# Turned maxima and outputs move from VectorE's ring of PSUM banks to the ring of the scores, read by ScalarE

## The diff under test

The turned maxima and the turned outputs take banks of `psB`, in the order in which ScalarE reads that ring (`ScoreBanks` numbers them), and ScalarE copies both to SBUF: the maxima to `max_rows`, the outputs with their sums to `out_y`. Once per half batch VectorE takes one reciprocal of the sums of all 16 heads and GpSimd multiplies, which writes `out_n`. VectorE keeps the maxima, the copies of turned batches and the additions of the projection. The steps "turn_batch" and "project" come three groups later in the plan.

```diff
-USES = ("max", "turn_max", "turn_out", "turn_batch", "project")
+USES = ("max", "turn_batch", "project")
...
+        if last and g == half + 4:
+            steps.append(("normalise", 0))
+        if project and g == 4:
+            steps.append(("normalise", 1))
-        if project and g in (3, 4):
-            steps.append(("turn_batch", g - 3))
-        if project and g in (5, 6):
-            steps.append(("project", g - 5))
+        if project and g in (6, 7):
+            steps.append(("turn_batch", g - 6))
+        if project and g in (8, 9):
+            steps.append(("project", g - 8))
...
+class ScoreBanks:
+    def __init__(self, rounds):
+        self.scores, self.maxima, self.outputs = {}, {}, {}
+        at = 0
+        for quad, plan in enumerate(rounds):
+            unit = 0
+            for step in plan:
+                if step[0] == "scores":
+                    for _ in range(2):
+                        self.scores[quad, unit] = at
+                        at, unit = at + 1, unit + 1
+                if step[0] == "turn_max":
+                    self.maxima[quad + step[1]] = at
+                    at += 1
+                if step[0] == "turn_out":
+                    self.outputs[quad - step[2], step[1]] = at
+                    at += 1
...
         last_plans[QUADS] = [("weigh", G - LATE + n, 1) for n in range(LATE)] + [
-                             ("turn_out", 1, 1),
+                             ("turn_out", 1, 1), ("normalise", 1),
                              ("turn_batch", 0), ("turn_batch", 1), ("project", 0), ("project", 1)]
...
 # GpSimd
+            def normalise(b, h):
+                pool.wait_ge(inverted, 2 * b + h + 1)
+                if b:
+                    pool.wait_ge(a_ready, turned_ready[b - 1])
+                pool.tensor_tensor(
+                    out_n[:, CT * h:CT * (h + 1), :].rearrange("p t (j d) -> p t j d", d=D),
+                    out_y[:, CT * h:CT * (h + 1), :, 0:D],
+                    inverse[:, CT * h:CT * (h + 1), :].unsqueeze(3).broadcast_to([P, CT, HEADS, D]),
+                    ALU.mult).then_inc(normalised, 1)
...
 # ScalarE
+            def copy_maxima(quad):
+                at = banks.maxima[quad]
+                act.wait_ge(b_ready, bank_free(at))
+                act.copy(max_rows[0:PARTS * QUAD * KB, quad % 2, :],
+                         psB[0:PARTS * QUAD * KB, at % SCORE_SLOTS, 0:P // 2].bitcast(BF16)).then_inc(b_read, 1)
+            def copy_turned(quad, h):
+                at, (batch, q) = banks.outputs[quad, h], divmod(quad, QUADS)
+                act.wait_ge(b_ready, bank_free(at))
+                if q == 0 and batch:
+                    act.wait_ge(normalised, 2 * (batch - 1) + h + 1)
+                act.copy(out_y[:, CT * h:CT * (h + 1), QUAD * q:QUAD * (q + 1), :],
+                         psB[:, at % SCORE_SLOTS, :].rearrange("p (t j w) -> p t j w", t=CT, j=QUAD)[:, :, :, 0:VW]
+                         ).then_inc(b_read, 1)
...
 # VectorE
+                    if kind == "normalise":
+                        h = step[1]
+                        dve.wait_ge(b_read, bank_read(banks.outputs[b * QUADS + QUADS - 1, h]))
+                        dve.reciprocal(inverse[:, CT * h:CT * (h + 1), :], out_y[:, CT * h:CT * (h + 1), :, D]
+                                       ).then_inc(inverted, 1)
-                    elif kind == "turn_max":
-                        dve.tensor_copy(max_rows[0:PARTS * QUAD * KB, (r + step[1]) % 2, :],
-                                        bank[0:PARTS * QUAD * KB, 0:P // 2].bitcast(BF16)).then_inc(a_free, 1)
-                    elif kind == "turn_out":
-                        _, h, back = step
-                        q = (r - back) % QUADS
-                        y = bank.rearrange("p (t j w) -> p t j w", t=CT, j=QUAD)
-                        dve.reciprocal(inverse[:, h, :, :], y[:, :, :, D]).then_inc(inverted, 1)
-                        dve.wait_ge(inverted, b * (2 * QUADS) + (2 * (r - back) + h + 1))
-                        dve.tensor_tensor(
-                            out_n[:, CT * h:CT * (h + 1), q * QUAD * D:(q + 1) * QUAD * D]
-                            .rearrange("p t (j d) -> p t j d", d=D),
-                            y[:, :, :, 0:D], inverse[:, h, :, :].unsqueeze(3).broadcast_to([P, CT, QUAD, D]),
-                            ALU.mult).then_inc(a_free, 1)
...
 # TensorE
                     elif kind == "turn_out":
                         _, h, back = step
                         pe.wait_ge(out_copied, b * (2 * QUADS) + (2 * (r - back) + h + 2))
+                        at = banks.outputs[b * QUADS + r - back, h]
+                        pe.wait_ge(b_read, bank_free(at))
                         for u in range(CT):
-                            mm = pe.transpose(bank[:, flat(u)], out_T[:, h, flat(u)], ident)
-                        mm.then_inc(a_ready, 1)
+                            mm = pe.transpose(psB[:, at % SCORE_SLOTS, flat(u)], out_T[:, h, flat(u)], ident)
+                        mm.then_inc(b_ready, 1)
```

More of the change, by code:

```diff
@@ L730, in _ @@
                 outputs(0, n)
-USES = ("max", "turn_max", "turn_out", "turn_batch", "project")
+USES = ("max", "turn_batch", "project")
+TURNS = ("turn_max", "turn_out")
 def uses(steps):
@@ L776, in blocks_of, with quad_steps @@
     return blocks, at
-def quad_steps(causal, previous, project, ahead):
+def quad_steps(causal, previous, project, ahead, last=False):
     lead = 0.38 if causal else 0.28
@@ L852, in ready, with slot @@
         return b * self.per_round + (self.base + self.start[r] + use)
[L854 to L862, removed]
+    def slot(self, b, r, use):
+        return self.ready(b, r, use) % MAX_SLOTS
+class ScoreBanks:
[15 more added lines that the diff above has]
+                    at += 1
 def attend(nc, outer, name, causal, X, next_norm, V, Q, K, qk_parts, stored, late_stores, loaded, w_out, bias_out,
@@ L894, in attend @@
         out_T = sb("out_T", [P, 2, CHUNK], F32)
-        inverse = sb("inverse", [P, 2, CT, QUAD], F32)
+        inverse = sb("inverse", [P, KB, HEADS], F32)
+        out_y = sb("out_y", [P, KB, HEADS, VW], F32)
         out_n = sb("out_n", [P, KB, C], F32)
@@ L909, in attend @@
         b_ready = sem("b_ready")
-        exp_done = sem("exp_done")
+        b_read = sem("b_read")
         masked = sem("masked")
@@ L919, in attend @@
         inverted = sem("inverted")
+        normalised = sem("normalised")
         x_stored = sem("x_stored")
@@ L933, in attend @@
         first_plan = first_steps(causal) + quad_steps(causal, False, False, 2)
-        round_plans = {r: quad_steps(causal, True, r == QUADS, 2) for r in range(1, QUADS + 1)}
-        last_plans = {r: quad_steps(causal, True, False, min(2, QUADS - 1 - r)) for r in range(1, QUADS)}
+        round_plans = {r: quad_steps(causal, True, r == QUADS, 2, r == QUADS - 1) for r in range(1, QUADS + 1)}
+        last_plans = {r: quad_steps(causal, True, False, min(2, QUADS - 1 - r), r == QUADS - 1) for r in range(1, QUADS)}
         last_plans[QUADS] = [("weigh", G - LATE + n, 1) for n in range(LATE)] + [
-                             ("turn_out", 1, 1),
+                             ("turn_out", 1, 1), ("normalise", 1),
                              ("turn_batch", 0), ("turn_batch", 1), ("project", 0), ("project", 1)]
@@ L942, in attend, with bank_free, bank_read @@
         end = Round(last_plans, uses(first_plan), PER_ROUND)
+        banks = ScoreBanks([first_plan] + [round_plans[r] for b in range(BATCH - 1) for r in range(1, QUADS + 1)]
+                           + [last_plans[r] for r in range(1, QUADS + 1)])
+        turned_ready = [middle.ready(b, QUADS, 0) + 1 + max(
+            n for n, step in enumerate(s for s in round_plans[QUADS] if s[0] in USES) if step[0] == "turn_batch")
+            for b in range(BATCH - 1)]
+        def bank_free(at):
+            return at + 1
+        def bank_read(at):
+            return at + 1 + SCORE_SLOTS
         def rounds(engine, quad):
@@ L1000, in quad @@
                     load(*batch_quad(b, r + 2))
-                use = 0
                 for step in rnd.plans[r]:
-                    use += step[0] in USES
                     if step[0] == "turn_max":
-                        sp.wait_ge(a_free, rnd.ready(b, r, use))
+                        sp.wait_ge(b_read, bank_read(banks.maxima[b * QUADS + r + step[1]]))
                         q = (r + step[1]) % QUADS
@@ L1051, in quad @@
                 for step in rnd.plans[r]:
+                    if step[0] == "normalise":
+                        normalise(b, step[1])
                     if step[0] == "scores":
@@ L1055, in quad @@
                         if causal and step[2] == PAIRS - 1 and kbs[0] >= 4 * h:
-                            pool.wait_ge(exp_done, b * (QUADS * U) + (r * U + unit + SCORE_SLOTS))
+                            pool.wait_ge(b_read, bank_read(banks.scores[b * QUADS + r, unit - 1]))
```

(64 more changed lines are left out.)

## The program it belongs to

```python
# attention a: causal; attention b: the same without a mask, other weights and biases
q, k, v = heads(layernorm(x) @ w)                     # (4, 16, 1024, 8), q and k rotated
att = softmax(where(causal, (q @ k.T) * 8 ** -0.5, min))
y = att @ v                                           # per head (1024, 8)
x = x + concat_heads(y) @ w_proj
x = x + ffn(layernorm(x))                             # twice in all: a, ffn, b, ffn
```

## Where the time went without the edit

| | whole span | 760 to 1440 us (mostly second attention) |
|---|---|---|
| TensorE (PE) busy | 1524.8 us (93%) | 666.79 us of 680 |
| VectorE (DVE) busy | 1380.0 us (84%) | 650.22 us of 680 |
| ScalarE (ACT) busy | 1131.0 us (69%) | 494.55 us of 680 |
| GpSimd (POOL) busy | 248.5 us (15%) | 32.45 us of 680 |
| granted TensorE clock | 0.956 | 0.95 |

### Its profile

How to read it: one execution, slowest core, us unless ns; L and a number is a source line. 1 busy time by engine, 2 the same in 40 slices (tenths; PEclk the granted TensorE clock), 3 DMA queues, 4 the chain that set the end, 5 groups by cost and what they waited for, 6 DMA issues and landing times. The chain is left out here.

```text
span 1639.4 us, 33327 instructions
## 1 busy us (share of the span) xinstructions
PE 1524.8 (93%) x11648; PEld 641.0 (39%) x11648; DVE 1380.0 (84%) x3454; ACT 1131.0 (69%) x2232; POOL 248.5 (15%) x401
## 2 busy tenths in 40 slices
PE   5599999999999899975999999999999999998998
PEld 3233344343343367641133333333333333323766
DVE  6798988888988178885999999999999999933787
ACT  4517766767767777753088887888778877887776
POOL 5702222222212211142020000000000000001110
PEclk9859999999999999986599999999999999999999
DMA  5521111111110000038601111111211112000000
GB/s 155 141 79 32 46 47 33 60 33 57 37 49 14 2 2 0 0 58 136 151 2 31 31 31 31 31 32 32 31 31 32 31 31 31 2 3 1 14 19 20
DMA packets 100994, 65.56 MB, mean 40 GB/s; under 512 B 62744, under 2 KB 85656, under 8 KB 100848
## 3 DMA queue, kind: packets, MB, share of 16 engines
q1 hardware_dynamic: 100848, 63.66, 17.4%
HBM read 46.06 MB, written 17.56 MB: 39 GB/s over the span
## 5 line engine op out<-in xcount | busy, mean ns | idle before, releaser
L1150 DVE TENSOR_REDUCE ab_maxima<-ab_psA 128x1 f32<-128x512 f32 x1024 | 631.8, 683 | 7.5 <-PE ab_psA L1219 6.8
L1115 ACT ACTIVATE ab_weights<-ab_psB 128x512 f32<-128x512 f32 x1024 | 527.8, 604 | 131.7 <-PE ab_psB L1266 131.6
L1115 ACT ACTIVATE aa_weights<-aa_psB 128x512 f32<-128x512 f32 (+1 forms) x640 | 303.1, 562 | 127.5 <-PE aa_psB L1266 127.0
L1219 PE MATMUL ab_psA<-K,Q 64*128 64x512 bf16 x1024 | 271.1, 403 | 16.7 <-DVE ab_maxima L1124 13.8
L1266 PE MATMUL ab_psB<-Q,K 64*128 64x512 bf16 x2048 | 274.7, 377 | 0.6
L1288 PE MATMUL ab_psO<-ab_weights,ab_values 128*9 128x512 f32 x2048 | 267.8, 595 | 0.4 <-ACT ab_weights L1115 0.4
L1150 DVE TENSOR_REDUCE aa_maxima<-aa_psA 128x1 f32<-128x512 f32 (+2 forms) x384 | 222.9, 639 | 30.9 <-PE aa_psA L1219 30.7
L1219 PEld LDWEIGHTS ab_psA<-K,Q 64*128 64x128 bf16 x1024 | 77.4, 94 | 303.4 <-DVE ab_maxima L1150 260.8
L1219 PE MATMUL aa_psA<-K,Q 64*128 64x512 bf16 (+3 forms) x768 | 181.6, 345 | 8.2 <-DVE aa_maxima L1145 6.0
L1266 PE MATMUL aa_psB<-Q,K 64*128 64x512 bf16 (+3 forms) x1536 | 175.4, 326 | 0.2
L1288 PE MATMUL aa_psO<-aa_weights,aa_values 128*9 128x512 f32 (+3 forms) x1536 | 154.5, 489 | 14.1 <-ACT aa_weights L1115 12.0
(11 more groups left out here) (153 smaller groups left out, 1491.8 us busy)
## 6 DMA issues: line engine op xcount, KB each, us to landing
Q<-q_parts_b SPq DMA_DIRECT2D x288, 32.0 KB
K<-k_parts_b SPq DMA_DIRECT2D x288, 32.0 KB
Q<-q_parts_a SPq DMA_DIRECT2D x64, 96.0 KB
K<-k_parts_a SPq DMA_DIRECT2D x64, 96.0 KB
q_parts_a<-qk_split SPq DMA_DIRECT2D x24, 128.0 KB, 2.4
k_parts_a<-qk_split SPq DMA_DIRECT2D x24, 128.0 KB, 2.4
q_parts_b<-qk_split SPq DMA_DIRECT2D x24, 128.0 KB, 2.8
k_parts_b<-qk_split SPq DMA_DIRECT2D x24, 128.0 KB, 3.2
```

Of the source, the lines that this page charges most:

```text
L1115: act.activation(weights[:, weight_slot(b, r, unit), 0:n], psB[:, unit % SCORE_SLOTS, 0:n], ACT.Exp, scale=SCALE).then_inc(exp_done, 1)
L1150: dve.tensor_reduce(maxima[:, s].rearrange("p (j t) h -> p j t h", t=KB)[:, j:j + pairs, qt, half:half + 1], bank[:, 0:pairs * n].rearrang ...
L1219: mm = pe.matmul(bank[:, xx * n:(xx + 1) * n], span(Q[q], 0, e, x + xx, P * qt, P), span(K[q], 0, e, x + xx, CHUNK * half, n), start=xx == ...
```

## A guess before measuring

VectorE's row maxima were taken to pace the second attention, with no engine full in the first. Gains of 16 and 10 us less 3 for the ends made 23, trimmed to 20: 1621 us, range 1605 to 1638.

## Measured

The edit saved 0.54% of the run time.

The kernel takes 1634.15 us, median of six runs (1630.49 to 1634.56), against 1641.38 us for six runs of the kernel before: a ratio of 0.9946, 95% interval 0.993 to 0.9962 (the two medians alone give 0.9956). By the medians that is 7.2 us less; 20 us less were forecast. The ratios go by fast executions alone; one slow one of 4755.31 us, of the kernel with ScalarE's copy done twice, is left out of that kernel's. The profiled execution took 1634.56 us, its span is 1632.8 us.

The account below looks back on a forecast made before the run.

Parts of the forecast that it names:

- 0.3 us of starving per output: Second attention: VectorE, fed by a ring of three banks during the four transposes, starves an estimated 0.3 us per turned output.
- the whole hole of a quad: Second attention: VectorE's gap per quad from two turned outputs and one copy of maxima, 2 x 0.75 + 0.21 = 1.7 us.
- TensorE has only some 0.2 us to spare in a group: Second attention: TensorE's slack in a group of about 2.47 us, put at some 0.2 us.
- For the second attention 16 us: Second attention: gain of 1.0 us per quad, 16 us in all.
- The two larger reciprocals per batch: VectorE's new reciprocals, two per batch at about 0.3 us each, cost 0.15 us a quad.
- Recovered by a quarter: First attention: of VectorE's 17 us of operations and its wait, a quarter comes back, 10 us.
- About 1.5 us: End of each attention: last half through copy, reciprocal and GpSimd product costs about 1.5 us each, 3 us together.
- The rival that would have made it slower: Copies in the scores' four-bank ring delay scores and exponentials 0.7 us each, 67 us of stall, about 1660 us; chance 0.09.
- some 45 us: Work the change takes off VectorE, set against the 67 us of stall in the slower case.

## Review

### Why the direction was right and the size was wrong

**The main cause.** The forecast was 20 us less, and 7.2 were measured. VectorE was relieved in the loop that it paces, but each turned output still costs that loop 0.59 us, since its four transposes run on TensorE ahead of the row maxima that VectorE waits for. The loop of the second attention goes in groups, from one weighing to the next, sixteen to a quad. In two groups of a quad an output is turned, in one the maxima. Their lengths, and those of a quad without the end of a batch:

| kernel | ordinary | with a turned output | with turned maxima | quad, us |
|---|---|---|---|---|
| before | 2.47 | 3.23 | 2.87 | 41.59 |
| after | 2.47 | 3.06 | 2.65 | 41.03 |
| after, one transpose of four | 2.47 | 2.73 | 2.65 | 40.37 |
| after, ScalarE's copy twice | 2.47 | 3.06 | 2.65 | 41.02 |
| after, maxima of 384 columns | 2.38 | 2.97 | 2.56 | 39.45 |

An output cost 0.76 us above an ordinary group and costs 0.59, so 0.17 us came back of each and 0.22 us of the maxima: 2 x 0.17 + 0.22 = 0.56 us a quad, and the quad fell by 0.56. With one transpose of the four left, an output cost 0.26 us, and the whole kernel took 1620.33 us.

**"0.3 us of starving per output": the step that failed.** The prediction let the whole hole of a quad (two outputs and one copy of maxima) come back, 1.7 us, less 0.3 us per output in which VectorE starves. It knew that the transposes hold TensorE 0.66 us, but let VectorE's ring of three banks hide half of that. The ring hides next to nothing: VectorE's stream has a hole of 0.57 us where there had been 0.75 us of work and waiting. VectorE takes 0.62 us per bank, and in an ordinary group, where its reductions run back to back, the three banks just last while TensorE multiplies the weights and brings the next pair of maxima. The Trainium skill, in "Perfetto Trace Analysis", section "Optimization Strategy", says that the same gap repeating on the engine that should be saturated can mean too few buffers. The trace agrees that far: the hole comes back behind every output. A fourth bank was not tried. Fifteen reductions took 9.28 us, so the 64 of a quad need 39.6 us; with shorter reductions TensorE did its own steps of a quad in 39.45 us. By this estimate a deeper ring could win back up to 1.4 us of the 41.03; no run shows whether it would.

**"TensorE has only some 0.2 us to spare in a group": too much.** It has 0.09 us. With VectorE's reductions cut to 384 of 512 columns the group went from 2.47 to 2.38 us and no further, VectorE then waiting 0.28 us in each. TensorE can gain 0.09 us a group on VectorE, and with three banks it cannot store that up for the 0.59 us of an output; this last is argued, not shown. For the second attention 16 us were forecast; its 14 quads after the first gave 7.6, and the first lost 3.4.

**The two larger reciprocals per batch: too little.** They were priced at 0.3 us each and took 0.54.

**"Recovered by a quarter" in the first attention: the size came out by luck.** Of 17 us of VectorE's operations and 26.4 us of its wait ahead of the small reciprocals a quarter, 10 us, was forecast to come back, and the stretch to its last weighing fell by 9.65, with an ordinary quad at 26.68 in place of 27.28 us. The quarter was a guess, and the wait was misread: 11.20 and 6.87 of the 26.4 us are two waits in the last quad, where VectorE has no maxima left and loses nothing, so only 8.3 us lay in the loop. There the idle time moved rather than went: ahead of the maxima, ended by TensorE, it rose from 29.8 + 3.4 to 38.6 + 8.8 us. With one transpose of the four left this quad, too, fell, to 26.35 us.

**"About 1.5 us" for each attention's end: too little.** The stretches with the two ends became 3.82 and 3.41 us longer. The last half now goes through ScalarE's copy, VectorE's reciprocal and GpSimd's product, and TensorE waits 2.42 us for it. Behind that wait TensorE's granted clock reads 0.66 and 0.70 in the next two windows of 5 us, and the projection's matmuls took 3.28 in place of 2.02 us. Sixteen transposes that nothing reads, put into that wait, kept the clock at 1.00 behind the last attention. From the last weighing to the first transposes of the feed-forward it then took 9.03 us, against 10.19 without them and 7.96 before: of the 3.41 us the longer chain itself costs 1.1, near the price, and most of the rest is the clock's. That kernel took 1627.56 us, 6.6 us less by the medians and 4.6 by the ratios to the kernel before. The Trainium skill, in "TensorE: Matmul & The Clock Gate", section "What's actually happening", calls the throttled state the default that activity releases; the run agrees, with 1.00 for 0.66 in the window behind the wait.

**The first quad of the second attention: not foreseen, and not settled.** It took 47.31 in place of 43.88 us. The copied maxima were ready at 805.61, but their store was issued at 807.15 behind other transfers of the same queue, TensorE waited 1.07 us for the rows, and its clock rose later (0.54 from 820 to 825 us, 0.71 before at the same time). This was not tried by itself. The stretch from the first feed-forward's first transposes to the second turned maxima, which holds this quad, lasted 283.1 us before, 287.9 after and 285.3 to 288.0 in the four kernels of the experiments.

**The rival that would have made it slower fell.** Copies in the scores' ring that hold back scores and exponentials were priced at 67 us of stall, against "some 45 us" taken off VectorE. The operations named come to 42 us (32 quads of two at 0.258, two at 0.291 and one at 0.210), and 29.3 us net were measured. Copying every output twice left the ratio at 0.9948 against 0.9946.

### What to carry to other kernels

When work is taken off the engine that sets the pace, look at what the producer ahead of it does in the same slot: a wait that the work had covered comes into sight, here 0.57 of 0.75 us. Take the distance to the engine that comes next from a run that shortens the first one's work, not from busy shares; here it was 0.09 us in 2.47. Price a longer chain at the end of a stage with what TensorE's clock does behind the wait, too; here that came to more than the chain itself, 1.1 of 3.41 us. And ask of a wait that is to be recovered whether the engine has other work at that time: 18.1 of 26.4 us here were idle time at the end.

### What the runs showed of the hardware that was not expected

- A lone float32 transpose of 128 x 128 took 0.26 us of TensorE's stream (in the kernel with one transpose of four left), four in a row 0.59.
- With ScalarE's copy done twice, its two copies of 128 x 144 of 0.28 us each started 0.17 us apart.
- Behind a wait of 2.42 us with TensorE busy for 1.87 of 5 us, the granted clock read 0.66; with sixteen transposes in the wait it read 1.00.
